# A graph layer's TensorE work cut into 32-column quarters, and its row arithmetic moved to GpSimd

## The chip, the cores and the metric

One core of one Trainium2 chip runs the whole program. The metric is the device time of one execution in microseconds (us). TensorE multiplies, VectorE (DVE), ScalarE (ACT) and GpSimd (POOL) compute element by element, SyncE (SP) issues transfers. Each engine runs its own instructions in the order in which the program lists them, and waits at semaphores for the others.

## What is computed

A graph network of two layers on 50,000 nodes with 160 features each (64 scalars and 32 vectors of 3) and 25,000 edges. Only layer 0 is touched by the change:

```python
row, col = (edge_index[0], edge_index[1])
xj0, xj1 = _split(node_features[col])
m0, m1 = _tp(xj0, xj1, e0, e1, wm000, wm011, wm101, wm110)
d0, d1 = _lin(xj0, xj1, lm0, lm1)
msgs = _merge(m0 + d0, m1 + d1)
agg = jax.ops.segment_sum(msgs, row, num_segments=N)
a0, a1 = _split(agg)
x0, x1 = _split(node_features)
u0, u1 = _tp(x0, x1, a0, a1, wu000, wu011, wu101, wu110)
ud0, ud1 = _lin(x0, x1, lu0, lu1)
return node_features + _merge(u0 + ud0, u1 + ud1)
```

`_tp` is linear in the aggregate, so the kernel computes the update of each edge's message and adds those up by node.

## The kernel before

**Batches.** `layer0_edges` walks 50 batches of 500 edges (4 tiles of 125). For a batch, GpSimd gathers the rows of both end nodes (`gather`, L461), ScalarE cuts and scales them (`part_0`, `edge_copies`, `scale_edges`), TensorE turns them and makes messages in 16 jobs (`prep`, L594, each copied out of the PSUM bank `small` by ScalarE's `prep`, L941), and then the update product runs over 36 slots. The gather of batch b+2, the jobs of batch b+1, the slots of batch b and the sums of batch b-1 run at the same time.

**Slots.** `SLOTS` lists them in groups of nine: `z x0 x1 x0 z x1 x0 x1 x0`. In each slot VectorE multiplies (`multiply`, L765). A z slot fills one of two buffers `pz` with two instructions (L777) from a PSUM ring that TensorE filled (`fill`, L652). An x0 or x1 slot fills `px` (L794). TensorE then sums over the products in units (`contract`, L675): a "w" unit multiplies half a `px` by `w_dir` (L684, 64 columns), a "sel" unit adds up a `pz` (L692, three units of 32 columns). Before sel, GpSimd adds the two halves of `pz` (`z_sums`, L508, L512, three instructions). A z slot may start when the sel units of the z slot two before are done, since there are two `pz`. The z slots are 0, 4, 9, 13, 18, 22, 27 and 31; they are groups g = 0 to 7.

**Order.** Tables of slot numbers set TensorE's order: `W_AT` and `SEL_AT` say in which slot a unit runs, `PREP_AT` gives the slot of each job, `SUM_AT` that of the four sums of the batch before (`sums`, L629: h = 0 and 1 fold the accumulators, L643 and L645, h = 2 and 3 add up equal nodes, L649). ScalarE walks the same tables. `LOW_AT` sets where VectorE makes the low part of an input (`input_low`, L759, L763), for which ScalarE must have copied the high part of job `J_X0` (L965, then L968).

**GpSimd's order in a batch** (`main`, L514): in group g it runs `z_sums(b, g)`. At g = 0 and 1 it also splits the gathered rows of batch b+1, at g = 3 it makes `dup`, and at g = 4, 5, 6, 7 it issues one scatter of batch b-1 (`scatter`, L494, L501) and one pair of gathers of batch b+2 (L463, L465):

```python
                if before and g >= 4:
                    scatter(b - 1, r, g - 4)
                if more2 and g >= 4:
                    gather(b + 2, q, (g - 4,))
```

ScalarE's `main` has, in slot 3, `part_0(b + 1)`, which waits for all gathers of batch b+1, and behind it the copy of sum h = 0:

```python
                if more and j == 3:
                    part_0(b + 1, 1 - q)
```

```python
                for h in range(NSUM):
                    if before and SUM_AT[h] == j:
                        sums(b - 1, 1 - q, h)
```

**Rows.** `rows_of` (VectorE, L796) works out from a count of equal nodes to which row each edge's sum is scattered: three instructions on 125x4 numbers (L800, L804, L809) at slots 21, 22 and 23.

**Widths.** `HALVES` and `SPLIT` cut most products to 64 columns of TensorE. Sel units take 32. The fills of z slots (L663) and the transposes (L591) take the width of their operand as one.

## Time and profile before

| what | value |
| --- | --- |
| median of 3 runs | 5068.29 us (5061.83 to 5074.54) |
| the profiled execution, its time | 5070.88 us |
| the profiled execution, its span | 5068.9 us |
| layer 0's slots (first to last z instruction) | 124.9 to about 3392 us |
| busy in the span: PE, DVE, ACT, POOL | 89%, 82%, 41%, 69% |
| mean granted clock of TensorE | 0.968 |

Busy time is the time in which at least one instruction of an engine was under way. A busy TensorE is not one at its peak. An idle time stands in brackets with what ended it.

### The profile page before, as it was taken

Reading aid. Unit: us, or ns where it says so; the run is one execution under the profiler, and the core shown is the slowest. Engines: PE = TensorE matmul, PEld = TensorE weight load, DVE = VectorE, ACT = ScalarE, POOL = GpSimd, SP = SyncE. Lnnn points to the kernel's source line nnn. Section 1 sums busy time; section 2 is a strip of 40 time slices with the busy share of each in tenths; the row PEclk is TensorE's granted clock in tenths of the full one; section 3 lists DMA queues with packets and bytes.
Section 4 is the critical chain, followed back from the end, with each engine's and each line's share of the span. In section 5 each row is a group of like instructions: output and inputs, shape, how many; then the busy total and the mean of one; then the engine's idle time right before and its main releaser. Section 6 shows DMA issues by size and latency. Waiting matters only on the chain. (4 is left out here: it accounts for less than half of the span.)

```text
span 5068.9 us, 98711 instructions
## 1 busy us (share of the span) xinstructions
PE 4514.9 (89%) x25848; PEld 2269.4 (45%) x25848; DVE 4144.2 (82%) x6126; ACT 2075.1 (41%) x5258; POOL 3514.3 (69%) x2815
## 2 busy tenths in 40 slices
PE   1889999999999998999999999988989999996887
PEld 0333333333333333333333333335756777664665
DVE  2889999999999998999999999976875666664887
ACT  1333333333333333333333333325654444443666
POOL 2578777777787777777777787760006888885666
PEclk9999999999999999999999999999999999998999
DMA  5966677676776676666676777748985666665987
GB/s 144 301 153 154 163 162 157 163 162 154 165 158 158 158 158 152 162 157 159 157 154 155 163 158 160 164 119 249 287 242 92 106 106 106 106 106 126 249 248 209
DMA packets 601078, 836.51 MB, mean 165 GB/s; under 512 B 233571, under 2 KB 526123, under 8 KB 601001
## 3 DMA queue, kind: packets, MB, share of 16 engines
q1 hardware_dynamic: 378920, 748.25, 58.0%
q0 software_dynamic: 214400, 84.80, 12.4%
q10 hardware_dynamic: 7680, 2.54, 0.2%
q8 instruction: 34, 0.56, 0.0%
q14 instruction: 44, 0.35, 0.0%
HBM read 656.29 MB, written 177.06 MB: 164 GB/s over the span
## 5 line engine op out<-in xcount | busy, mean ns | idle before, releaser
L512 POOL TENSOR_TENSOR pz<-pz 128x500 f32<-128x500 f32 x1200 | 1470.3, 1255 | 529.6 <-DVE pz L777 418.5
L684 PE MATMUL acc<-px,w_dir 128*64 128x500 f32 x5600 | 1337.5, 591 | 8.5 <-DVE px L794 8.3
L794 DVE TENSOR_TENSOR px<-sx,a0P 128x1000 f32<-128x1000 f32 x800 | 947.4, 1184 | 24.0 <-DMA sx<-x_rows 19.1
L777 DVE TENSOR_TENSOR pz<-ring,a1T 128x1500 f32<-128x1500 f32 x400 | 686.2, 1716 | 243.0 <-PE acc L692 229.5
L794 DVE TENSOR_TENSOR px<-ring,a1T 128x1000 f32<-128x1000 f32 x600 | 714.7, 1191 | 3.2 <-PE ring L671 1.5
L777 DVE TENSOR_TENSOR pz<-ring,x1T 128x1500 f32<-128x1500 f32 x400 | 683.4, 1709 | 0.0
L684 PEld LDWEIGHTS acc<-px,w_dir 128*64 128x64 f32 x5600 | 391.6, 138 | 524.1 <-issue 432.0
L1526 POOL DMA_INDIRECT xg<-x,idst x200 | 253.6, 1268 | 451.5 <-DMA ef<-in_edge_attr_dram 358.5
L501 POOL DMA_INDIRECT upd<-osum,row x200 | 404.6, 2023 | 142.4 <-issue 87.5
L692 PE MATMUL acc<-pz,sel_w 128*32 128x500 f32 x2400 | 460.6, 630 | 11.0 <-POOL pz L512 11.0
L1535 POOL DMA_INDIRECT agg<-osum,row x200 | 411.0, 2055 | 78.0 <-issue 56.7
L671 PE MATMUL ring<-stk,sel_x 96*64 96x500 bf16 x2400 | 378.8, 394 | 21.6 <-DVE px L794 16.6
L663 PE MATMUL ring<-x0hl,w 128*128 128x500 f32 x800 | 289.2, 443 | 5.7 <-DVE pz L777 3.5
L463 POOL DMA_INDIRECT xs<-in_x_dram,isrc x200 | 249.3, 1246 | 64.5 <-issue 55.3
L465 POOL DMA_INDIRECT xd<-in_x_dram,idst x200 | 242.7, 1214 | 60.9 <-issue 60.9
L1184 PE MATMUL sbank<-w_skip,nT 128*125 128x192 f32 (+2 forms) x1200 | 226.8, 346 | 49.1 <-ACT nT L1192 44.1
L671 PEld LDWEIGHTS ring<-stk,sel_x 96*64 96x64 bf16 x2400 | 113.9, 111 | 317.5 <-issue 213.3
L663 PE MATMUL ring<-a0hl,w 128*128 128x500 f32 x800 | 246.5, 390 | 0.0
L663 PEld LDWEIGHTS ring<-x0hl,w 128*128 128x128 f32 x800 | 119.6, 189 | 267.5 <-issue 101.9
L965 ACT ACTIVATE xeT<-small 128x500 f32<-128x500 f32 x200 | 117.4, 587 | 281.5 <-PE small L591 281.5
L1966 ACT ACTIVATE ob<-z,offz,rsz 125x160 f32<-125x160 f32 x400 | 175.5, 509 | 134.8 <-DVE offz L2046 134.8
L965 ACT ACTIVATE a1T<-small 128x500 f32<-128x500 f32 x150 | 88.1, 587 | 341.7 <-PE small L626 341.7
(216 smaller groups left out, 7856.6 us busy)
## 6 DMA issues: line engine op xcount, KB each, us to landing
sx<-x_rows SPq DMA_DIRECT2D x1600, 250.0 KB
agg<-zero SPq DMA_DIRECT2D x50, 672.0 KB
al<-agg SPq DMA_DIRECT2D x50, 672.0 KB
shT<-unit_by_tile SPq DMA_DIRECT2D x150, 187.5 KB, 4.1
upd<-zero SPq DMA_DIRECT2D x20, 1400.0 KB
xn<-in_x_dram SPq DMA_DIRECT2D x50, 560.0 KB
un<-upd SPq DMA_DIRECT2D x50, 560.0 KB
x<-x1n SPq DMA_DIRECT2D x50, 560.0 KB
```

What stands on the lines that cost most here:

```text
L463: pool.indirect_dma_start(xs[0:P, t, :], None, x, bass.IndirectOffsetOnAxis(ap=isrc[0:P, q, t:t + 1], axis=0)).then_inc(gat[q], 16)
L465: pool.indirect_dma_start(xd[0:P, t, :], None, x, bass.IndirectOffsetOnAxis(ap=idst[0:P, q, t:t + 1], axis=0)).then_inc(gat[q], 16)
L501: pool.indirect_dma_start(upd, bass.IndirectOffsetOnAxis(ap=row[0:P, q, t:t + 1], axis=0), osum[0:P, t, :], None, compute_op=ALU.add).then ...
L512: pool.tensor_tensor(p[:, k, :], p[:, k, :], p[:, 3 + k, :], ALU.add).then_inc(pool_done, 1)
L663: m = pe.matmul(to[:, i, 0:W], wt[:, part, 4 * g:4 * g + 4, :].rearrange("u w v -> u (w v)"), hl[:, q, :], start=(part == 0), stop=(part = ...
L671: m = pe.matmul(to[64 * h:64 * h + 64, i, 0:W], sel[:, at + 64 * h:at + 64 * h + 64], of, start=True, stop=True)
L684: m = pe.matmul(acc0[at, 0:W], w_dir[:, n, :], (px0 if of == "x0" else px1)[:, i, h, :], start=(u in OPENS), stop=(u in CLOSES))
L692: m = pe.matmul(acc1[at, 0:W], sel_w[:, row:row + 32], pz[:, g % 2, k, :], start=(u in OPENS), stop=(u in CLOSES))
L777: dve.tensor_tensor(p[:, 3 * i:3 * i + 3, :], of[:, i, 0:W].unsqueeze(1).to_broadcast([128, 3, W]), by[:, q, :, :], ALU.mult).then_inc(op_ ...
L794: dve.tensor_tensor(to, of, by, ALU.mult).then_inc(op_done, 1)
L1526: pool.indirect_dma_start(xg[0:P, q, t, :], None, x1, at).then_inc(gat[q], 16)
L1535: pool.indirect_dma_start(agg, bass.IndirectOffsetOnAxis(ap=row[0:P, q, t:t + 1], axis=0), osum[0:P, q, t, :], None, compute_op=ALU.add).t ...
```

## The change

- `W_AT`, `SEL_AT`, `SUM_AT`, `PREP_AT` and `LOW_AT` get other numbers. `W_SPLIT` is emptied, so that both units of an x0 or x1 slot run in one slot.
- `QUARTERS` takes the place of `HALVES`, and `SPLIT` gets four parts: spreads (x1 jobs and x1 fills), messages, sums and w units run as 32-column products. The count of products of a batch goes from 236 to 416, and the number of places in TensorE's order at which the width changes from 35 to 18.
- `turn_quarters` makes the transposes of `J_X0`, the three `J_STK` and `J_S` as plain products with the identity, 32 columns each. Only the four edge jobs (`WHOLE_JOBS`) keep whole transposes.
- `rows_of` leaves VectorE. GpSimd runs it as five instructions behind `z_sums` of g = 4.

```diff
-W_AT = {1: 4, 2: 3, 3: 5, 5: 9, 6: 9, 7: 9, 8: 9}
-W_SPLIT = {7: 1, 8: 1}
-SEL_AT = {0: (8, 8, 8), 4: (11, 11, 11)}
+W_AT = {1: 2, 2: 4, 3: 5, 5: 9, 6: 9, 7: 9, 8: 9}
+W_SPLIT = {}
+SEL_AT = {0: (7, 7, 7), 4: (9, 9, 9)}
...
-SUM_AT = [3, 7, 9, 12]
-PREP_AT = [13, 15, 16, 18, 19, 20, 21, 22, 23, 24, 26, 27, 28, 30, 32, 34]
-LOW_AT = [13, 30]
-
-ROW_AT = [21, 22, 23]
+SUM_AT = [3, 7, 10, 13]
+PREP_AT = [14, 16, 17, 18, 19, 20, 20, 21, 22, 23, 24, 25, 27, 31, 32, 34]
+LOW_AT = [14, 27]
+
+WHOLE_JOBS = [4, 5, 6, 7]
...
+        def rows_of(b, q):
+            n = b * 5 + 5
+            hold(pool, cnt_ready, b * T + 2 * T)
+            pool.tensor_scalar(later_[0:P, :], cnt[0:P, :], 1.0, None, ALU.min).then_inc(rows_made, 1)
+            hold(pool, rows_made, n + 1)
+            pool.tensor_tensor(move[0:P, :], later_[0:P, :], gap[0:P, ds(b * T, T)], ALU.mult).then_inc(rows_made, 1)
+            hold(pool, rows_made, n + 2)
+            pool.tensor_tensor(rowf[0:P, :], move[0:P, :], idx_all[0:P, ds(b * T, T)], ALU.add).then_inc(rows_made, 1)
+            hold(pool, rows_made, n + 3)
+            pool.tensor_copy(row_all[0:P, ds(b * T, T)], rowf[0:P, :]).then_inc(rows_made, 1)
+            pool.tensor_copy(row[0:P, q, :], rowf[0:P, :]).then_inc(rows_made, 1)
...
+                if g == 4:
+                    rows_of(b, q)
                 if more2 and g == 4:
...
-        HALVES = (slice(0, 64), slice(64, 128))
-        SPLIT = ((0, 64), (64, P))
+        QUARTERS = tuple(slice(32 * c, 32 * c + 32) for c in range(4))
+        SPLIT = ((0, 32), (32, 64), (64, 96), (96, P))
...
+        def turn_quarters(bank_, srcs, K, ops):
+
+            for t in range(T):
+                for lo in range(0, K, 32):
+                    m = pe.matmul(bank_[lo:lo + 32, t * P:(t + 1) * P], srcs(t)[:, lo:lo + 32], ops[0:P, 0:P], start=True, stop=True)
+            return m
...
-                for h in range(2):
-                    m = pe.matmul(to[64 * h:64 * h + 64, i, 0:W], sel[:, at + 64 * h:at + 64 * h + 64], of,
+                for h in range(4):
+                    m = pe.matmul(to[32 * h:32 * h + 32, i, 0:W], sel[:, at + 32 * h:at + 32 * h + 32], of,
...
-                m = pe.matmul(acc0[at, 0:W], w_dir[:, n, :], (px0 if of == "x0" else px1)[:, i, h, :],
-                              start=(u in OPENS), stop=(u in CLOSES))
+                for r in range(2):
+                    m = pe.matmul(acc0[64 * c + 32 * r:64 * c + 32 * r + 32, 0:W], w_dir[:, n, 32 * r:32 * r + 32],
+                                  (px0 if of == "x0" else px1)[:, i, h, :], start=(u in OPENS), stop=(u in CLOSES))
...
-                dve.scalar_tensor_tensor(out=move[0:P, :], in0=cnt[0:P, :], scalar=1.0, in1=gap[0:P, at],
-                                         op0=ALU.min, op1=ALU.mult).then_inc(rows_made, 1)
...
-                dve.tensor_tensor(row_all[0:P, at], move[0:P, :], idx_all[0:P, at], ALU.add).then_inc(rows_made, 1)
...
-                dve.tensor_copy(row[0:P, q, :], row_all[0:P, at]).then_inc(rows_made, 1)
```

**GpSimd behind the sums of g = 4.** Before, the scatter (L501) and the gathers (L463, L465) come at once:

```order
L512 TENSOR_TENSOR pz<-pz 128x500 x3
L501 DMA upd<-osum,row 50125x160
L463 DMA xs<-in_x_dram,isrc 125x160
L465 DMA xd<-in_x_dram,idst 125x160
L512 TENSOR_TENSOR pz<-pz 128x500 x3
```

and in the changed kernel (`later`, `move`, `rowf` are the steps of `rows_of`):

```order
L526 TENSOR_TENSOR pz<-pz 128x500 x3
L499 TENSOR_SCALAR later<-cnt 125x4
L501 TENSOR_TENSOR move<-later,gap 125x4
L503 TENSOR_TENSOR rowf<-move,idx_all 125x4
L505 COPY row_all<-rowf 125x4
L506 CAST row<-rowf 125x4
L515 DMA upd<-osum,row 50125x160
L465 DMA xs<-in_x_dram,isrc 125x160
L467 DMA xd<-in_x_dram,idst 125x160
L526 TENSOR_TENSOR pz<-pz 128x500 x3
```

Five small instructions now stand between the sums and all that follows on GpSimd.

**TensorE from the sel units of g = 0 to the job `J_X0` (slots 7 to 14).** Before (L692 sel, L671 x1 fill, L649 sums h = 2 and 3, L684 w units, L663 z fill, L591 the transposes of `xs`):

```order
L692 MATMUL acc<-pz,sel_w 32x500 x3
L671 MATMUL ring<-stk,sel_x 64x500 x4
...
L684 MATMUL acc<-px,w_dir 64x500 x8
L663 MATMUL ring<-x0hl,w 128x500 x2
L663 MATMUL ring<-a0hl,w 128x500 x2
L692 MATMUL acc<-pz,sel_w 32x500 x3
...
L684 MATMUL acc<-px,w_dir 64x500 x2
L591 MATMUL small<-ident,xs 64x125 x4
```

and now:

```order
L716 MATMUL acc<-pz,sel_w 32x500 x3
L694 MATMUL ring<-stk,sel_x 32x500 x8
L708 MATMUL acc<-px,w_dir 32x500 x16
L716 MATMUL acc<-pz,sel_w 32x500 x3
...
L686 MATMUL ring<-x0hl,w 128x500 x2
L686 MATMUL ring<-a0hl,w 128x500 x2
L708 MATMUL acc<-px,w_dir 32x500 x4
L694 MATMUL ring<-stk,sel_x 32x500 x8
...
L708 MATMUL acc<-px,w_dir 32x500 x4
L614 MATMUL small<-ident,xs 32x125 x8
```

The sel units of g = 1 moved ahead of the z fill, and the job `J_X0` has one more pair of w units and one more x1 fill ahead of it.

## Rows read from the trace of the kernel before

**Rows 1.** Page, costliest groups: busy, mean ns, idle before and its releasers

```profile
L777 DVE TENSOR_TENSOR pz<-ring,a1T 128x1500 f32<-128x1500 f32 x400 | 686.2, 1716 | 243.0 <-PE acc L692 229.5
```

**Rows 2.** Waits of ten batches (1000 to 1652 us): total us, times, longest

```profile
ACT parts L972 <- DMA xd<-in_x_dram,idst: 59.3, 10, 7.9
...
DVE pz L777 <- PE acc L692: 43.2, 30, 5.2
...
PE small L643 <- ACT accs L1012: 23.6, 8, 3.9
```

**Rows 3.** Timeline of DVE, slots 9 to 18 of one batch: start us, us

```profile
1530.35 1.72 DVE L777 TENSOR_TENSOR pz<-ring,a1T 128x1500 f32<-128x1500 f32 x1 [4.08 <-PE acc L692]
...
1537.29 1.72 DVE L777 TENSOR_TENSOR pz<-ring,a1T 128x1500 f32<-128x1500 f32 x1 [0.29 <-PE acc L692]
...
1540.67 0.67 DVE L763 TENSOR_TENSOR x0hl<-small,x0hl 64x500 fp32r<-64x500 f32 x1
1541.37 1.20 DVE L794 TENSOR_TENSOR px<-ring,a1T 128x1000 f32<-128x1000 f32 x1
...
1547.43 1.71 DVE L777 TENSOR_TENSOR pz<-ring,x1T 128x1500 f32<-128x1500 f32 x1
```

**Rows 4.** Timeline of POOL, groups g = 4 to 7 of the same batch

```profile
1549.32 3.69 POOL L512 TENSOR_TENSOR pz<-pz 128x500 f32<-128x500 f32 x3 [3.70 <-DVE pz L777]
...
1584.04 1.22 POOL L465 DMA_INDIRECT xd<-in_x_dram,idst  x1 [0.30 <-issue]
```

**Rows 5.** Timeline of all engines, up to slot 9 of the next batch

```profile
1587.22 3.66 POOL L512 TENSOR_TENSOR pz<-pz 128x500 f32<-128x500 f32 x3 [1.96 <-DMA upd<-osum,row]
...
1591.11 0.71 ACT L972 ACTIVATE parts<-xs 125x384 bf16<-125x384 f32 x1 [7.45 <-DMA xd<-in_x_dram,idst]
1591.73 0.42 ACT L1012 ACTIVATE accs<-small 125x320 f32<-125x320 f32 x1
...
1592.44 0.48 PE L643 MATMUL small<-fold,acc0T 128*64 128x64 f32 x4 [3.39 <-ACT accs L1012]
...
1593.70 1.89 PE L692 MATMUL acc<-pz,sel_w 128*32 128x500 f32 x6
...
1595.79 1.72 DVE L777 TENSOR_TENSOR pz<-ring,a1T 128x1500 f32<-128x1500 f32 x1 [4.69 <-PE acc L692]
```

**Rows 6.** Windows: PE, PEld, DVE, ACT, POOL busy, then the granted clock, DMA share, GB/s

```profile
1592.40:1595.50 3.10, 3.06 (x22) 1.26 (x22) 0.00 (x0) 2.21 (x6) 3.10 (x4) 0.51 0.56 172
```

**Rows 7.** Timeline of PE, slots 9 to 14 of the first batch

```profile
1531.52 3.52 PE L684 MATMUL acc<-px,w_dir 128*64 128x500 f32 x16
1534.97 0.72 PE L663 MATMUL ring<-x0hl,w 128*128 128x500 f32 x2
...
1536.06 1.04 PE L692 MATMUL acc<-pz,sel_w 128*32 128x500 f32 x6
1537.03 0.76 PE L649 MATMUL small<-accs,eq 125*64 125x160 f32 x8
...
1538.67 0.59 PE L591 MATMUL small<-ident,xs 125*64 125x125 f32 x4
1539.18 0.61 PE L671 MATMUL ring<-stk,sel_x 96*64 96x500 bf16 x4
1539.63 1.85 PE L684 MATMUL acc<-px,w_dir 128*64 128x500 f32 x8
```

**Rows 8.** Groups of POOL by form: small instructions

```profile
L1995 POOL TENSOR_TENSOR rsz<-vez,half 125x4 f32<-125x4 f32 x100 | 104.8, 1048 | 18.4 <-POOL vez L1993 18.2 <-DVE al L2028 0.2
...
L1993 POOL TENSOR_SCALAR vez<-mvz 125x4 f32<-125x4 f32 x100 | 23.1, 231 | 15.5 <-DVE mvz L2041 14.1 <-issue 0.7 <-ACT ob L1966 0.7
...
L540 POOL MEMSET one<- 128x1 f32 x1 | 0.1, 98 | 0.0
```

**Rows 9.** Groups of DVE by form, 500 to 2000 us (23 batches)

```profile
L809 DVE CAST row<-row_all 125x4 int32 x23 | 16.9, 736 | 0.0
...
L804 DVE TENSOR_TENSOR row_all<-move,idx_all 125x4 f32 x23 | 3.4, 147 | 0.0
```

More of the change, by code:

```diff
@@ L205, in layer0_edges @@
     move = sb("move", [128, T])
+    later_ = sb("later", [128, T])
+    rowf = sb("rowf", [128, T])
     row = sb("row", [128, 2, T], I32)
@@ L496, in scatter @@
                 pool.wait_ge(zeroed, n_zeroed)
-                hold(pool, rows_made, b * 3 + 6)
+                hold(pool, rows_made, b * 5 + 10)
                 hold(pool, job_done, sum_no(b, 3) + 1)
@@ L615, in prep @@
                 hold(pe, job_done, job_no(b, J_STK + 2) + 1)
-                for c in HALVES:
+                for c in QUARTERS:
                     m = pe.matmul(bk[c, 0:W], sel_rep[:, c], stk[:, q, k, :], start=True, stop=True)
@@ L619, in prep @@
                 hold(pe, job_done, job_no(b, J_S) + 1)
-                for c in HALVES:
+                for c in QUARTERS:
                     pe.matmul(bk[c, 0:W], msg_a[:, c], xeT[:, 0, :], start=True, stop=False)
-                for c in HALVES:
+                for c in QUARTERS:
                     m = pe.matmul(bk[c, 0:W], msg_s[:, c], xpeT[:, :], start=False, stop=True)
             else:
-                for c in HALVES:
+                for c in QUARTERS:
                     m = pe.matmul(bk[c, 0:W], msg_k[:, c], xeT[:, 1 + j - J_A1, :], start=True, stop=True)
@@ L701, in main @@
                         fill(b, q, r)
-                for n in range(J_X1):
+                for n in WHOLE_JOBS:
                     if more and PREP_AT[n] == j:
@@ L710, in main @@
                         sums(b - 1, 1 - q, h)
-                for n in range(J_X1, NPREP):
-                    if more and PREP_AT[n] == j:
+                for n in range(NPREP):
+                    if more and n not in WHOLE_JOBS and PREP_AT[n] == j:
                         prep(b + 1, 1 - q, n)
@@ L794, in multiply, with main @@
             dve.tensor_tensor(to, of, by, ALU.mult).then_inc(op_done, 1)
-        def rows_of(b, q, step, first):
-            at, n = ds(b * T, T), b * 3 + 3
-            if step == 0:
-                dve.wait_ge(cnt_ready, b * T + 2 * T)
-                dve.scalar_tensor_tensor(out=move[0:P, :], in0=cnt[0:P, :], scalar=1.0, in1=gap[0:P, at],
-                                         op0=ALU.min, op1=ALU.mult).then_inc(rows_made, 1)
-            elif step == 1:
-                dve.wait_ge(rows_made, n + 1)
-                dve.tensor_tensor(row_all[0:P, at], move[0:P, :], idx_all[0:P, at], ALU.add).then_inc(rows_made, 1)
-            else:
-                if not first:
-                    dve.wait_ge(osum_free, b)
-                hold(dve, rows_made, n + 2)
-                dve.tensor_copy(row[0:P, q, :], row_all[0:P, at]).then_inc(rows_made, 1)
-        def main(b, q, more=True, first=False):
+        def main(b, q, more=True):
             dve.wait_ge(job_done, job_no(b, NPREP - 1) + 1)
@@ L814, in main @@
                 multiply(b, q, j)
-                if j in ROW_AT:
-                    rows_of(b, q, ROW_AT.index(j), first)
                 if j in LOW_AT and more:
@@ L933, in _ @@
         dve.wait_ge(u_out, 160)
-        main(0, 0, first=True)
+        main(0, 0)
         sweep(dve, main)
```

13 lines of the change are left out of this document (6 added, 7 removed).

## The prediction

> **What bounds the kernel now.** Start with the costliest groups: VectorE's z instruction sat idle 229.5 us for a TensorE product of line 692, the sel units [rows 1]. Read alone, that says that TensorE is late, which the change would cure. The list of waits shows what TensorE itself waited for. In ten batches, VectorE waited 43.2 us for sel units, TensorE 23.6 us for ScalarE's copy `accs`, and ScalarE's `part_0` 59.3 us for the gathers, once in every batch [rows 2]. So the sel units are late because something else is.
>
> The timeline gives the whole loop. Slot 9 of a batch begins at 1530.35 [rows 3] and slot 18 ends so that GpSimd's sums of g = 4 start at 1549.32 [rows 4]: 18.97 us. GpSimd then runs g = 4 to 7 with their scatters and gathers and ends its last gather at 1584.04 + 1.22 = 1585.26: 35.94 us [rows 4]. ScalarE's `part_0` starts at 1591.11, when the rows have landed (5.85 us), the copy `accs` at 1591.73 (0.62), TensorE's sums h = 1 at 1592.44 (0.71), the sel units of g = 0 at 1593.70 (1.26), and slot 9 of the next batch at 1595.79 (2.09) [rows 5]. The sum is 65.44 us, the period of a batch. At no point of this loop is there slack: GpSimd had waited 3.70 us for VectorE's slot 18, TensorE 3.39 us for ScalarE, and VectorE 4.69 us for TensorE [rows 4, 5]. VectorE, between slot 18 and slot 9, has those 4.69 us to spare, and TensorE has its 3.39 us. A second way to the sel units, GpSimd's own sums of g = 0, ends at 1587.22 + 3.66 = 1590.88, 2.8 us earlier [rows 5], so it does not bind. The question is what the change does to this loop.
>
> **GpSimd's five instructions.** They stand behind the sums of g = 4, in the 35.94 us, and everything behind them on that queue is later by their full time: four scatters, eight gathers, the sums of g = 5, 6 and 7. The trace has one small arithmetic instruction on GpSimd of this size, 231 ns, and one of two inputs with 1048 ns, which raises to a power [rows 8]. The simplest small instruction takes 98 ns [rows 8]. A wait of GpSimd for its own last result costs 18.2 us in 100 times, 0.18 each [rows 8], and there are three. I take 0.23 for the minimum, 0.2 for each of the two products and sums, because the 1048 ns belong to a power and the 231 ns are nearest, and 0.1 for each of the two copies: 0.23 + 0.4 + 0.2 + 3 x 0.18 = 1.37, and as consecutive instructions overlap a little, **1.3 us** in each batch. Bounds: five times 98 ns and the waits, 1.0; with 1048 ns for both products, 0.23 + 2.1 + 0.2 + 0.54 = 3.1.
>
> The Trainium skill, GPSIMD Engine Reference (Engine selection), advises against this very move: elementwise work with two inputs is about two times slower on GpSimd than on VectorE. No row here shows it for such small operands; VectorE's own sum of 125x4 took 147 ns [rows 9]. By the page it would be 0.29 on GpSimd, the term 1.5 and the sum below 9 us higher.
>
> **VectorE's three instructions** go. The costliest, the copy, took 736 ns [rows 9]. They ran at slots 21 to 23, in the part where VectorE has 4.69 us to spare, so they are worth nothing in the loop: **0**. If GpSimd were no bound, this would be up to some 1.5 us in each batch. The same cover hides whatever moves between slot 18 and slot 9: the sel units of g = 5 to 7 that now stand earlier and may hold up TensorE's fills until GpSimd has done its sums. That too would have to exceed 4.69 us plus the 1.3 by which the landing is later.
>
> **Sums h = 1** now issue twice as many products of half the width. Four column groups at once stream the same columns as two did, so only the number of instructions grows. They took 1.26 us [rows 5]. Bounds: 0, and 1.26 if instructions are the limit. The sel units take six device instructions in 0.97 us in three column groups [rows 7], so groups run side by side; I take **+0.1**.
>
> **Slots 9 to 18.** Slot 13 waited 0.29 us for sel units [rows 3] that now stand ahead of the z fill: that wait goes. But the job `J_X0` moves from slot 13 to 14, and VectorE's low part waits for it. It started at 1538.67 and the low part at 1540.67 [rows 3, 7]. Ahead of it now stand one more pair of w units, a quarter of the 3.45 us from 1531.52 to 1534.97, 0.86, and one more x1 fill, 1539.63 - 1539.18 = 0.45 [rows 7]. The job itself becomes four tiles of 125 columns of float32 products, as many columns as one pair of w units, 0.86 in place of 0.51 [rows 7]. Fewer changes of width give back some of it: the sel units took 1537.03 - 1536.06 = 0.97 against 0.86 for a pair that streams as long [rows 7], 0.11 for the two changes around them, and there are two fewer on this stretch. Low part ready: 1540.67 + 0.86 + 0.45 + 0.35 - 0.11 = 1542.2. VectorE gets there at 1537.00 (slot 13 without its wait) + 3.26 + 1.2 = 1541.4 and ends the low part at 1542.9; before, it was through both slot 14 and the low part at 1541.37 + 1.20 = 1542.6 [rows 3]. **+0.3**, with bounds of -0.4 (no wait at either place) and +0.9 (twice the delay).
>
> The Trainium skill, TensorEngine Tiling (Array Packing), Key Properties, says that a change of tiling mode drains TensorE. That is the rule that speaks for this change, as there are 17 changes fewer in a batch. The 0.11 us for two agree with it in kind. Were the whole 17 x 0.055 = 0.9 us on the loop, the sum below would fall by 44 us; I count only the two that are.
>
> **Sum.** 1.3 + 0 + 0.1 + 0.3 = 1.7 us in each batch whose period goes through the gathers; of 50 batches the first and the last two do not, 47 periods: 80 us. The last batches run without gathers and are bound by VectorE, which loses its three instructions: -2. So the profiled execution of 5070.9 us becomes 5149. It stood 2.6 us above the median, so against the median 5068.3 the forecast is **5146 us**, 1.5% slower.
>
> **The rivals.**
>
> A, faster: the stretch from landing to slot 18 shrinks by more than GpSimd adds. The place is TensorE behind its 3.39 us of idleness. The six sel instructions there lasted 1.89 us and elsewhere 1.04 [rows 5, 7], and the granted clock of that stretch was 0.51, the lower level of 1.2 GHz [rows 6], after 3.39 us without a product. If its denser instructions or another position of the wait keep it at 2.4 GHz, sums and sel take about 0.6 + 0.9 less together, and with the 0.29 of slot 13 and no new wait for the low part it gives 1.3 - 1.5 - 0.3 = -0.5 a batch, 5044 us. It decides once more than 1.3 us are saved there. For it: the clock falls just there. Against it: the gathers now land later still, so the idle time in front of the sums should grow. If against my reading TensorE is the bound everywhere, all of the 229.5 us could go: 4840 us. The 3.39 us of TensorE waiting in the middle speak against that.
>
> B, hidden landing: the time from the last gather's issue to `part_0` is 5.85 us [rows 4, 5], on queues shared with VectorE's loads. If other transfers set the landing rather than the issue, the 1.3 us vanish in it, and 0.4 a batch stays: 5085 us. Against it: the later scatter and gather instructions are issued one by one without a wait.
>
> C, quarters do not run four abreast. Then x1 fills take 0.86 for 0.45, the sums double, and the low part comes still later: 1.7 + 1.2 + 2 x 0.43 + 0.5 = 4.3 a batch, 5268 us. Three abreast is seen, four is not.
>
> That the change does not do what it says is ruled out for the widths (TensorE's order has 18 changes for 35); whether they were worth anything is the forecast's own question.
>
> **How the numbers follow.** About 0.3%, 15 us, is what a measurement can tell from no change. The forecast gets 0.66, A 0.14, B 0.12, C 0.08. Of the forecast all but a little lies above 5083, of B rather more than half. So slower 0.78, same 0.08, faster 0.14. The range goes up by the bounds of the terms (1.9 + 0.4 + 0.6 = 2.9 a batch gives 5203) and down towards A, leaving out most of A and all of C: 5050 to 5205.
>
> **What would show each step.** Right: in the timeline of GpSimd some 1.3 us between the sums of g = 4 and the first scatter, and from there no idle time up to the last gather; `part_0` still waiting for gathers in all batches; TensorE idle ahead of h = 1 for 3 us or more; a period near 67.1 us; VectorE's wait in front of slot 9 grown to 6 us or more. Wrong: a period under 65.4, slot 9 without a wait, small GpSimd instructions of 0.5 us and more, or VectorE waiting mainly for fills or for `small`.

## The result and the profile after

The changed kernel takes **5164.26 us** (median of 4 runs, 5159.86 to 5173.48) against 5066.45 us (4 runs, 5061.83 to 5074.54) before: a ratio of 1.0184, 95% interval 1.0168 to 1.0199. It is slower. The profiled execution has a span of 5162.0 us against 5068.9, at a mean granted clock of 0.969 against 0.968.

The page's shares and costliest groups of the changed kernel (busy us, mean ns of one, idle time before and its releasers; L801 is the z instruction that was L777, L716 the sel units that were L692, L526 the sums that were L512):

```profile
PE 4540.8 (88%) x40348; PEld 2490.6 (48%) x40348; DVE 4095.8 (79%) x5976; ACT 2078.6 (40%) x5258; POOL 3570.0 (69%) x3065
...
q8 instruction: 334, 5.47, 0.5%
...
L801 DVE TENSOR_TENSOR pz<-ring,a1T 128x1500 f32<-128x1500 f32 x400 | 685.7, 1714 | 231.6 <-PE acc L716 139.3
L818 DVE TENSOR_TENSOR px<-ring,a1T 128x1000 f32<-128x1000 f32 x600 | 714.7, 1191 | 123.0 <-PE ring L694 123.0
...
L686 PE MATMUL ring<-x0hl,w 128*128 128x500 f32 x800 | 290.2, 444 | 61.4 <-issue 52.1
```

Read against [rows 1], this looks like a success: VectorE's wait for sel units fell from 229.5 to 139.3 us. But 123.0 us in front of the x1 products (waiting for the x1 fills, L694) and 92.2 us in front of the z products (waiting for the z fills) are new, so VectorE waits more than before. The last row shows a wait that no semaphore explains, and the line of queue 8 (instructions: packets, MB, share) belongs to it; before, that line was "34, 0.56".

Where the loop got longer stands in GpSimd's timeline, groups g = 4 to 7 of one batch (start us, us). It answers to [rows 4]:

```profile
1590.78 3.69 POOL L526 TENSOR_TENSOR pz<-pz 128x500 f32<-128x500 f32 x3 [4.92 <-DVE pz L801]
1594.45 0.24 POOL L499 TENSOR_SCALAR later<-cnt 125x4 f32<-125x4 f32 x1
1594.95 0.20 POOL L501 TENSOR_TENSOR move<-later,gap 125x4 f32<-125x4 f32 x1 [0.26 <-POOL later L499]
1595.39 0.20 POOL L503 TENSOR_TENSOR rowf<-move,idx_all 125x4 f32<-125x4 f32 x1 [0.25 <-POOL move L501]
1595.83 0.18 POOL L505 COPY row_all<-rowf 125x4 f32 x1 [0.23 <-POOL rowf L503]
1595.97 0.18 POOL L506 CAST row<-rowf 125x4 int32<-125x4 f32 x1
1597.78 2.07 POOL L515 DMA_INDIRECT upd<-osum,row  x1 [1.63 <-PE small L607]
...
1606.85 2.02 POOL L515 DMA_INDIRECT upd<-osum,row  x1 [0.20 <-issue]
...
1628.75 1.22 POOL L467 DMA_INDIRECT xd<-in_x_dram,idst  x1 [0.30 <-issue]
```

The five instructions take 1594.45 to 1596.15, 1.7 us. Behind them GpSimd stands idle for another 1.63 us before the scatter, where every other scatter follows its sums by 0.20 us. The releaser that is named, a TensorE transpose, is of another job: it raises the same semaphore as job `J_X0`, for which GpSimd waits at this place and which was done by 1582. Experiments 1 to 4 come back to it.

The rest of the loop, to slot 9 of the next batch (TensorE, then VectorE), answers to [rows 5]:

```profile
1634.97 0.43 PE L666 MATMUL small<-fold,acc0T 128*32 128x64 f32 x8 [2.84 <-ACT accs L1018]
...
1636.01 1.08 PE L716 MATMUL acc<-pz,sel_w 128*32 128x500 f32 x3
```

```profile
1638.09 1.72 DVE L801 TENSOR_TENSOR pz<-ring,a1T 128x1500 f32<-128x1500 f32 x1 [3.89 <-PE acc L716]
```

ScalarE's `part_0` still waits for the gathers once in each batch. The list of waits over the same ten batches as in [rows 2] (us, times, longest):

```profile
ACT parts L978 <- DMA xd<-in_x_dram,idst: 67.6, 10, 7.6
...
DVE pz L801 <- PE acc L716: 30.6, 19, 4.2
...
DVE px L818 <- PE ring L694: 25.3, 19, 2.0
...
PE small L666 <- ACT accs L1018: 23.1, 9, 3.2
```

So the loop is the one that the prediction followed. Worked out from the start times in the timelines, as means over batches 4 to 45, its steps in us are (from the start of one to the start of the next, where no end is named):

| step | before | after |
| --- | --- | --- |
| slot 9 to GpSimd's sums of g = 4 | 19.37 | 19.25 |
| sums of g = 4 to the first scatter | 3.87 | 6.94 |
| first scatter to the end of the last gather instruction | 33.16 | 32.16 |
| from there to `part_0` (landing) | 4.25 | 4.65 |
| `part_0` to slot 9 | 4.54 | 3.86 |
| period | 65.2 | 66.9 |

Layer 0, from the first z instruction to the last, took 3391.8 - 124.9 = 3266.9 us before and 3469.4 - 126.2 = 3343.2 now: **76.3 of the 93.1 us** that the span grew by. The other 15.5 us lie behind the last z instruction (1677.1 to 1692.6 us), in code that the change leaves alone, and 1.3 ahead of the first. In the profiled executions of the experiments that last part took anything between 1677 and 1697 us with the same code in it. I count it as spread between programs; why it is so wide stays open. Below, "layer 0" is always this stretch of one profiled execution, while times and ratios come from all executions. The executions of one kernel lie mostly within 15 us of their median (28 at most), so a difference in layer 0 of less than some 15 us says little by itself.

### The profile page after: what moved, and what is told of

Read it like the earlier page. It is cut to its first block and busy times, and to the rows that moved or that the text cites. A ratio compares the mean times of both kernels' runs of the same rounds, so it can differ in the third digit from the quotient of the medians.

```text
span 5162.0 us, 128030 instructions
## 1 busy us (share of the span) xinstructions
PE 4540.8 (88%) x40348; PEld 2490.6 (48%) x40348; DVE 4095.8 (79%) x5976; ACT 2078.6 (40%) x5258; POOL 3570.0 (69%) x3065
## 3 DMA queue, kind: packets, MB, share of 16 engines
q0 software_dynamic: 214400, 84.80, 12.3%
q8 instruction: 334, 5.47, 0.5%
## 5 line engine op out<-in xcount | busy, mean ns | idle before, releaser
L526 POOL TENSOR_TENSOR pz<-pz 128x500 f32<-128x500 f32 x1200 | 1477.6, 1263 | 477.5 <-DVE pz L801 383.5
L708 PE MATMUL acc<-px,w_dir 128*32 128x500 f32 x11200 | 1420.0, 594 | 15.8 <-issue 11.9
L801 DVE TENSOR_TENSOR pz<-ring,a1T 128x1500 f32<-128x1500 f32 x400 | 685.7, 1714 | 231.6 <-PE acc L716 139.3
L818 DVE TENSOR_TENSOR px<-ring,a1T 128x1000 f32<-128x1000 f32 x600 | 714.7, 1191 | 123.0 <-PE ring L694 123.0
L708 PEld LDWEIGHTS acc<-px,w_dir 128*32 128x32 f32 x11200 | 469.6, 111 | 496.6 <-issue 389.3
L801 DVE TENSOR_TENSOR pz<-ring,x1T 128x1500 f32<-128x1500 f32 x400 | 683.1, 1708 | 0.0
L716 PE MATMUL acc<-pz,sel_w 128*32 128x500 f32 x2400 | 496.0, 608 | 17.7 <-POOL pz L526 17.7
L694 PE MATMUL ring<-stk,sel_x 96*32 96x500 bf16 x4800 | 471.1, 387 | 21.2 <-DVE px L818 11.6
L686 PE MATMUL ring<-x0hl,w 128*128 128x500 f32 x800 | 290.2, 444 | 61.4 <-issue 52.1
L694 PEld LDWEIGHTS ring<-stk,sel_x 96*32 96x32 bf16 x4800 | 158.8, 98 | 286.1 <-issue 212.8
L465 POOL DMA_INDIRECT xs<-in_x_dram,isrc x200 | 250.8, 1254 | 65.3 <-issue 61.9
```

The lines of the kernel that those rows point to most:

```text
L465: pool.indirect_dma_start(xs[0:P, t, :], None, x, bass.IndirectOffsetOnAxis(ap=isrc[0:P, q, t:t + 1], axis=0)).then_inc(gat[q], 16)
L526: pool.tensor_tensor(p[:, k, :], p[:, k, :], p[:, 3 + k, :], ALU.add).then_inc(pool_done, 1)
L686: m = pe.matmul(to[:, i, 0:W], wt[:, part, 4 * g:4 * g + 4, :].rearrange("u w v -> u (w v)"), hl[:, q, :], start=(part == 0), stop=(part = ...
L694: m = pe.matmul(to[32 * h:32 * h + 32, i, 0:W], sel[:, at + 32 * h:at + 32 * h + 32], of, start=True, stop=True)
L708: m = pe.matmul(acc0[64 * c + 32 * r:64 * c + 32 * r + 32, 0:W], w_dir[:, n, 32 * r:32 * r + 32], (px0 if of == "x0" else px1)[:, i, h, :] ...
L716: m = pe.matmul(acc1[at, 0:W], sel_w[:, row:row + 32], pz[:, g % 2, k, :], start=(u in OPENS), stop=(u in CLOSES))
```

## The experiments

Three readings were to be told apart: that GpSimd's five instructions cost what the change costs, by their place on a queue without slack; that the quarters on TensorE cost it; and that the landing of the gathers sets the period, whenever GpSimd issues them.

### 1 to 4: the two halves of the change, and the place of the row arithmetic

`e1_rows_ahead`, on the changed kernel:

```diff
             for g in range(GROUPS):
+                if g == 4:
+                    rows_of(b, q)
                 z_sums(b, g)
...
-                if g == 4:
-                    rows_of(b, q)
```

> The changed kernel with the five row instructions put ahead of the sums of g = 4, where GpSimd idles for 4 to 5 us, instead of behind them. Theory (the loop through the gathers is the bound, and the step from the sums of g = 4 to the first scatter, 6.94 us against 3.87 before, is its new cost): that step returns to 3.87 us, and the period of a batch falls from 66.86 by 2 to 3 us, less what VectorE's new waits for fills take once the loop lets go: 5020 to 5070 us. Rival (the quarters of TensorE, with VectorE's new waits for fills at slots 23 and 25, are what made it slower): the period stays within 0.5 us, 5140 to 5165 us.

`e2_rows_alone`: the kernel before, with nothing but the row arithmetic on GpSimd, behind the sums of g = 4.

```diff
-ROW_AT = [21, 22, 23]
...
+                if g == 4:
+                    rows_of(b, q)
```

> The kernel before with the row instructions alone moved to GpSimd behind the sums of g = 4; TensorE unchanged. Theory: the step from the sums to the first scatter goes from 3.87 to 6.9 us, VectorE loses 0.9 us that it had to spare, and the period rises by 2 to 3 us: 5160 to 5210 us, slower than the whole change. Rival (the row instructions cost only their own 1.0 us of busy time): 5110 us. Rival (the quarters made it slower): within 10 us of the kernel before.

`e3_quarters_alone`: the changed kernel, with the rows back on VectorE at slots 21 to 23.

```diff
+ROW_AT = [21, 22, 23]
...
-                if g == 4:
-                    rows_of(b, q)
```

> The changed kernel with the row instructions back on VectorE at slots 21 to 23. Theory: the loop is the one of before less what the sums and sel units behind ScalarE's copy gained (about 0.5 us), but VectorE now has its row instructions and its new waits for fills on top: period 64.2 to 65.5, 5020 to 5080 us. Rival (quarters are the loss): 5130 us or more.

`e4_rows_behind`: the changed kernel, the rows behind the first pair of gathers.

```diff
-                if g == 4:
-                    rows_of(b, q)
...
                     gather(b + 2, q, (g - 4,))
+                if g == 4:
+                    rows_of(b, q)
```

> The changed kernel with the row instructions behind the first gather of g = 4, so that the seven semaphore waits of the first scatter and gather follow the long sums again. If the 1.5 us of idle time in front of the first scatter are those waits, worked off one by one because nothing long runs ahead of them, the scatter again starts 0.2 us after the sums and the row instructions cost about 1.8 us where they now stand: 5100 us, 60 less than the change. If the 1.5 us are a price of a transfer behind a small instruction or a wait for something else, they stay at a later place or at the same one: 5155 to 5170 us.

Measured; layer 0 as the difference to the 3266.9 us of the kernel before; the steps as in the table above. Each ratio is to the kernel before on the same chip, where that took 5066.45 us beside the changed kernel, 5084.19 beside `e1` to `e4`, 5079.52 beside `e5` to `e8`, and 5074.54 beside `e9` to `e12`; so ratios are compared across the experiments, not microseconds:

| kernel | us | ratio (interval) | layer 0 | sums to scatter | scatter to last gather | landing | period |
| --- | --- | --- | --- | --- | --- | --- | --- |
| changed | 5164.26 | 1.0184 (1.0168 to 1.0199) | +76.3 | 6.94 | 32.16 | 4.65 | 66.9 |
| `e1_rows_ahead` | 5117.55 | 1.0069 (1.0051 to 1.0087) | +32.8 | 3.88 | 33.40 | 4.88 | 65.8 |
| `e2_rows_alone` | 5129.04 | 1.0088 (1.0066 to 1.0109) | +45.2 | 6.94 | 32.11 | 2.43 | 66.1 |
| `e3_quarters_alone` | 5130.51 | 1.0087 (1.0062 to 1.0111) | +53.7 | 3.87 | 33.57 | 4.52 | 66.3 |
| `e4_rows_behind` | 5131.21 | 1.0098 (1.0076 to 1.012) | +60.4 | 3.87 | 34.0 | 4.85 | 66.4 |

- **GpSimd's place accounts for half or more.** The same five instructions, moved to a place where GpSimd waits anyway, give back 1.15% of 1.84%. Alone, on the kernel before, they cost 0.88%.
- **TensorE's half of the change accounts for the rest.** It is called "the quarters" here, but it is the widths, the plain transposes and the new tables of slots together, and no run separates them. Without a single instruction more on GpSimd it costs 0.87%. The prediction had +0.4 a batch for all of TensorE's part; here it is 1.1. Experiment 6 shows what half of it was.
- **The landing holds in part.** With the rows alone the landing fell from 4.25 to 2.43 us, so of 3.07 us more on GpSimd only 0.9 reached the period. In the other kernels it lay between 4.5 and 4.9. What sets it, no run separates.

The expectations fared worse than the prediction. By their ratios, on the base of 5066 us, the four are 5101, 5111, 5111 and 5116 us. `e1_rows_ahead` and `e3_quarters_alone` lie between theory and rival. `e2_rows_alone` has the time of the rival that counts only the instructions' own, although its scatter moved by the full 3.07 us, as the theory had it. `e4_rows_behind` has the scatter 0.2 us behind the sums, as expected, but is 16 us over its 5100.

The rows cost 3.07 us in front of the scatter, whichever widths TensorE has, and only 1.7 of it are the instructions. With the rows ahead, GpSimd's timeline reads:

```profile
1568.11 0.24 POOL L499 TENSOR_SCALAR later<-cnt 125x4 f32<-125x4 f32 x1 [2.02 <-ACT junk L1039]
...
1569.62 0.18 POOL L506 CAST row<-rowf 125x4 int32<-125x4 f32 x1
1569.92 3.69 POOL L526 TENSOR_TENSOR pz<-pz 128x500 f32<-128x500 f32 x3
1573.80 2.06 POOL L515 DMA_INDIRECT upd<-osum,row  x1 [0.19 <-issue]
```

and with the rows behind the gathers:

```profile
1586.96 1.22 POOL L467 DMA_INDIRECT xd<-in_x_dram,idst  x1 [0.30 <-issue]
1588.21 0.26 POOL L499 TENSOR_SCALAR later<-cnt 125x4 f32<-125x4 f32 x1
...
1589.77 0.18 POOL L506 CAST row<-rowf 125x4 int32<-125x4 f32 x1
1589.98 3.71 POOL L526 TENSOR_TENSOR pz<-pz 128x500 f32<-128x500 f32 x3
1593.88 2.05 POOL L515 DMA_INDIRECT upd<-osum,row  x1 [0.19 <-issue]
```

A scatter right behind the sums starts 0.2 us after them; the scatter behind the five small instructions starts 1.6 us after them. The scatter and the waits in front of it are the same ones in both; in between, five instructions of 0.2 us replaced one piece of 3.7 us.

The trace has GpSimd's waits one by one (`hold`, L141). Eight stand in front of the first scatter: five for the buffers into which the gathers write, three for the scatter (zeroed rows, `row`, `osum`). In the kernel before they pass between 1549.45 and 1550.38, while the first of the three sums runs (1549.32 to 1550.58). In the changed kernel they pass between 1595.94 and 1596.81, none takes longer than 0.16 us, and the last is through 0.67 us after the last small instruction. From there to the start of the scatter it is another 0.97 us. Behind the sums too the scatter starts only 0.8 to 1.1 us after the last record of GpSimd's sequencer in front of it (batches 4 to 45 of the kernel before and of `e4_rows_behind`), but there the sums run on meanwhile. So the 1.63 us are 0.67 of waits and 0.97 of a scatter getting under way. Long sums hide both, and short instructions hide neither.

### 5: `part_0` later

If ScalarE's copy `accs` is late only because it stands behind `part_0` in slot 3, `part_0` might go behind the sums. `e5_part0_later` does that to the kernel before, `e6_ahead_part0_later` to `e1_rows_ahead`:

```diff
-                if more and j == 3:
-                    part_0(b + 1, 1 - q)
...
-                if more and j == SCALE_AT:
-                    scale_edges(b + 1, 1 - q)
                 for h in range(NSUM):
                     if before and SUM_AT[h] == j:
                         sums(b - 1, 1 - q, h)
+                if more and j == 7:
+                    part_0(b + 1, 1 - q)
...
+                if more and j == 10:
+                    scale_edges(b + 1, 1 - q)
```

> The kernel before with ScalarE's part_0 moved from slot 3 to slot 7, behind its copies of sums h = 0 and 1 (part_1 and edge_copies at slot 8, scale_edges at slot 10), and GpSimd's split_x, split_rest and edge_products one group later. So sums h = 1 and the sel units of g = 0 no longer wait for the gathers. Theory (the loop through the gathers sets the period): VectorE's wait in front of slot 9, 3.5 us in the mean, goes, the period falls from 65.2 to between 61 and 63 us, 100 to 200 us faster than before. Rival (TensorE is the bound and its wait for the copy only shows where it has slack): the period stays above 64.7 us, less than 20 us gained.

> The changed kernel with the row instructions ahead of the sums of g = 4 and the same move of part_0. Theory: off the loop, the period is set by VectorE (59 to 60 us of instructions) and TensorE (some 59 us and, in every second batch, the 2 us at the top of its loop); 60.5 to 62.5 us, at or below the other kernel with part_0 later. Rival (the quarters cost TensorE time everywhere): 1% or more slower than the other kernel with part_0 later.

Measured: 5294.49 us, 1.0409 (1.0378 to 1.044), and 5300.32 us, 1.0435 (1.0412 to 1.0458). Both miss. The waits of VectorE over the same ten batches of `e5_part0_later` name what took over:

```profile
DVE x0hl L763 <- ACT x0hl L968: 33.2, 10, 3.9
...
DVE pz L777 <- PE acc L692: 12.3, 19, 1.1
```

The wait for sel units is gone from slot 9 (0.1 us on average; 12.3 us in all slots of the ten batches, 43.2 in [rows 2]), and VectorE waits 3.3 us a batch for the copy of job `J_X0`, as ScalarE now does the edge scaling of some 5 us just ahead of it. Taking a wait away by moving some 7 us of ScalarE's work moved it to the next place at which ScalarE has to be in time. In this kernel VectorE's cast of experiment 6 also took 4.2 to 4.3 us in 44 of 50 batches; `e6_ahead_part0_later`, which has no cast on VectorE, is as slow, and there VectorE waits 5.0 us a batch for the same copy.

### 6: the cast

In `e3_quarters_alone` VectorE's int32 cast of 125x4 numbers took 4478 ns on average over the ten batches, and 736 ns before [rows 9]. `e7_quarters_cast_early` moves the three row instructions one slot up:

```diff
-ROW_AT = [21, 22, 23]
+ROW_AT = [20, 21, 22]
```

> The quarters with the row instructions on VectorE at slots 20, 21 and 22 in place of 21, 22 and 23. With them at 21 to 23 the last one, a cast of 125x4 numbers, lasted 4.4 us in every batch and ended with GpSimd's sums; one slot earlier GpSimd issues transfers. If the cast waits for GpSimd's arithmetic, it lasts 0.15 us again and the kernel is 20 to 45 us faster than with the rows at 21 to 23. If it waits for its data, it stays over 3 us and so does the time.

Measured: 5110.19 us, 1.0059 (1.0035 to 1.0082), layer 0 +26.8, period 65.7. The groups of VectorE by form, 1000 to 1652 us (the trace has nine of `e3_quarters_alone`'s ten), first that kernel, then this one:

```profile
L818 DVE CAST row<-row_all 125x4 int32 x9 | 40.3, 4478 | 0.0
```

```profile
L818 DVE CAST row<-row_all 125x4 int32 x10 | 5.3, 532 | 0.0
```

All three instructions moved, but only the cast changed its length by more than 0.1 us. Layer 0 became 26.9 us shorter. What it stood behind is seen in `e3_quarters_alone`, VectorE and then GpSimd:

```profile
1589.21 1.20 DVE L803 TENSOR_TENSOR px<-ring,a1T 128x1000 f32<-128x1000 f32 x1 [0.16 <-PE ring L679]
1590.33 4.42 DVE L818 CAST row<-row_all 125x4 int32 x1
1594.67 1.18 DVE L803 TENSOR_TENSOR px<-sx,a0P 128x1000 f32<-128x1000 f32 x1
```

```profile
1589.78 1.22 POOL L466 DMA_INDIRECT xd<-in_x_dram,idst  x1 [0.30 <-issue]
1591.03 3.69 POOL L513 TENSOR_TENSOR pz<-pz 128x500 f32<-128x500 f32 x3
1594.91 2.03 POOL L502 DMA_INDIRECT upd<-osum,row  x1 [0.19 <-issue]
```

The cast ends at 1594.75, the sums at 1594.72. But it did not begin beside the sums. It began 0.55 us into the issue of the last gather in front of them (1589.78 to 1591.00), and the sums follow that gather 0.03 us later. The casts of three kernels, all batches:

| kernel | the cast begins, us after the start of a gather's instruction | it lasts | casts |
| --- | --- | --- | --- |
| before | 0.302 to 0.326 | 0.15 us | 41 |
| before | 0.328 to 0.336 | 4.6 us, to the end of the sums | 5 |
| `e3_quarters_alone` | 0.340 to 0.587 | 4.4 to 4.6 us, to the end of the sums | 46 |
| `e7_quarters_cast_early` | 0.674 to 0.706, the first gather of a pair | 0.51 to 0.54 us, to the end of that gather | 46 |

The remaining four casts of each kernel begin beside no gather and are short. Three of them, before and in `e3_quarters_alone`, begin in the middle of a sum and last 0.16 to 0.37 us, at most to the end of that one sum. So the expectation had the wrong partner. The cast does not wait out the arithmetic that it begins beside. If it begins more than 0.33 us into the issue of a gather, it is held until GpSimd pauses: 0.3 us lie between the two gathers of a pair, but only 0.03 between the last gather and the sums. The Trainium skill, SBUF — State Buffer, "SBUF: two separate sides", says that VectorE, in a two-port mode or with two inputs in SBUF, and GpSimd share a pair of ports as an exclusive lock, held for a whole instruction by whoever starts first. That GpSimd's gather started first and the cast was held agrees. That the lock passes on to the three sums, and that a cast at 0.30 to 0.33 us still gets through, the page does not give; whether this cast is in a two-port mode, no trace shows. The quarters change nothing in this by themselves: they shift VectorE against GpSimd by some tenths of a microsecond, and the cast, which in 41 of 46 batches had come just in time, now came too late in every one.

In layer 0 of the profiled executions, half of what `e3_quarters_alone` cost belongs to this meeting (53.7 and 26.8 us). By the ratios it is a third (0.87% and 0.59%, some 14 us, where 20 to 45 were expected), and their intervals overlap; what is certain is the length of the cast. With the rows out of VectorE's way (`e1_rows_ahead`) or early (`e7_quarters_cast_early`) the quarters cost 0.69% and 0.59%. The changed kernel's own +76.3 us in layer 0 is then close to the rows alone and the quarters with an early cast, 45.2 + 26.8 = 72.0; the ratios add up less well, 0.88% + 0.59% = 1.47% of 1.84%.

### 7: the length of TensorE's loop

TensorE's unexplained wait of 52.1 us ("issue") stands at the first product of each pass of its loop over two batches but the first:

```profile
1684.38 1.04 PE L716 MATMUL acc<-pz,sel_w 128*32 128x500 f32 x6
1687.62 0.71 PE L686 MATMUL ring<-x0hl,w 128*128 128x500 f32 x2 [2.21 <-issue]
```

Queue 8 moved 334 packets and 5.47 MB of instructions in the changed kernel, and 34 and 0.56 MB before. The quarters raise the products of a batch from 236 to 416, so the body of the loop is longer. `e8_long_loop` makes the kernel before issue the same instructions from a body of four batches, 11 passes:

```diff
-        sweep(pe, main)
+        with pe.Fori(0, (NB - 6) // 4) as i:
+            main(4 * i + 1, 1)
+            main(4 * i + 2, 0)
+            main(4 * i + 3, 1)
+            main(4 * i + 4, 0)
+        main(NB - 5, 1)
...
```

> The kernel before with TensorE's loop holding four batches instead of two: same instructions in the same order, 11 passes of some 264 KB instead of 23 of 132 KB. If a loop body over a certain size between 132 and 211 KB is fetched anew in every pass, the instruction queue carries some 3 MB more and TensorE idles about 2 us at the top of each pass, 11 times; of that at most 22 us, and with the 3.4 us it has to spare rather 0 to 10 us, show in the time. If the changed kernel's 300 further instruction packets have another cause, the queue stays at 0.56 MB.

Measured: 5098.94 us, 1.0035 (1.0023 to 1.0047), layer 0 +28.5. From its page:

```profile
q8 instruction: 197, 3.23, 0.3%
...
L663 PE MATMUL ring<-x0hl,w 128*128 128x500 f32 x800 | 292.2, 447 | 35.4 <-issue 30.6
```

The waits stand at the top of ten passes, 2.2 to 3.9 us each. Layer 0 grew by 28.5 us in the profiled execution, but that was the slowest of nine. Over all of them the kernel is 0.35% slower, 18 us, which is less than 2 us a pass; 0 to 10 had been expected, 22 at most. So a loop whose body has to be fetched again lets TensorE stand for 2 to 4 us a pass, and here more than half of that shows in the time. The Trainium skill, Runtime: NRT & Kernel Launch, "Instruction fetch mechanics", says that a taken branch whose target is not in the buffer stalls for a fetch; this agrees.

Then the loop written out should give the quarters their 52 us back. `e9_quarters_unrolled` does it to `e7_quarters_cast_early`, `e12_after_unrolled` to the changed kernel:

```diff
-        sweep(pe, main)
+        for b in range(1, NB - 1):
+            main(b, b % 2)
```

> The quarters alone (row instructions on VectorE at slots 20 to 22) with TensorE's loop written out in full. If the fetch at the top of the pass is what the quarters cost, the 0.6% go and the kernel is level with the one before or up to 0.5% faster; if four column groups or the new positions cost it, it stays 0.4% or more slower.

> The changed kernel with TensorE's loop written out in full, so that it is never taken back; the instructions of a batch and their order are the same. If the 52 us of idle time in front of the first z fill of a pass come from fetching the loop body anew after the jump, they go, and of them what the loop through the gathers does not hide shows: 10 to 40 us less, 5120 to 5155 us. Rival (any instruction stream over the size stalls as often, jump or not): no gain, or a loss.

Measured: 5133.01 us, 1.0117 (1.01 to 1.0133), layer 0 +51.3; and 5160.12 us, 1.0169 (1.0152 to 1.0186), layer 0 +80.1. The waits are gone; the row of `e12_after_unrolled` that had 52.1 us of issue:

```profile
L686 PE MATMUL ring<-x0hl,w 128*128 128x500 f32 x800 | 289.3, 443 | 7.2 <-DVE px L819 3.2 <-DVE pz L802 1.9 <-PEq L766 0.4
```

Yet `e12_after_unrolled` is no faster than the changed kernel beyond the intervals, and `e9_quarters_unrolled` is slower than the kernel that it was made from (their intervals do not meet). Written out, queue 8 still brings 4.51 MB in 275 packets, but no wait shows for it. In `e7_quarters_cast_early` the batches with a fetch had a landing of 4.43 us, and the others 5.53; written out, both have 5.1 to 5.5, and slots 9 to 18 take 0.4 us more. `e9_quarters_unrolled` also ran at a lower clock (0.960 to 0.963 on average, for 0.965 to 0.972), whose share is not separated. In `e12_after_unrolled` the landing fell from 4.65 to 3.86 us, while slots 9 to 18 rose by 0.26 and the way from `part_0` to slot 9 by 0.56; the period stayed 66.9. A stall of TensorE in one place was paid back in another. Why is open. For the changed kernel it follows that taking its 52 us of fetch away gains nothing that can be measured.

### 8: the copy ahead of the gathers

`e5_part0_later` moved too much. In `e10_copy_first` only the comparison of indices (`equal`, from slot 10 to 2) and the copies of the sums go ahead of `part_0`, which stays in slot 3. `e10_copy_first` is the kernel before with that; `e11_all_copy_first` is the changed kernel with that, with the rows ahead of the sums of g = 4, and with TensorE's loop written out.

```diff
+                if j == 2:
+                    equal(b, q, not before)
...
-                if more and j == 3:
-                    part_0(b + 1, 1 - q)
...
                 for h in range(NSUM):
                     if before and SUM_AT[h] == j:
                         sums(b - 1, 1 - q, h)
+                if more and j == 3:
+                    part_0(b + 1, 1 - q)
...
-                if j == 10:
-                    equal(b, q, not before)
```

> The kernel before with two steps of ScalarE in another place: its copy of sums h = 0 ahead of part_0 in slot 3, and equal in slot 2 in place of slot 10, where ScalarE waits for the gathers. TensorE's sums h = 1 no longer wait for the gathers, ScalarE's work behind them is 2 us shorter. Theory: the sel units of g = 0 are early, the wait in front of slot 9 goes, but TensorE's sums h = 2 still wait for the copy of h = 1 behind part_0, so 1 to 3 us of the 3.5 are gained: 50 to 140 us faster. Rival (another wait of ScalarE or the gathers takes its place, as when part_0 was moved to slot 7): no change or slower.

> The changed kernel with the row instructions ahead of the sums of g = 4, the same two steps of ScalarE moved, and TensorE's loop written out. Sums h = 2 stand at slot 10 here, behind the w units and the sel units of g = 1, so that they hold up less. Theory: the fastest of all, 2 to 4% faster than before (4880 to 4980 us). Rival: the job of x0 at slot 14 is the next bound, as ScalarE's scaling stands ahead of it; then within 1% of before.

Measured: 5037.49 us, 0.993 (0.9913 to 0.9947), and 5029.39 us, 0.9921 (0.9898 to 0.9944). **Both beat both kernels**, and their intervals overlap. The gain is smaller than either theory had (50 to 140 us, and 2 to 4%); for `e11_all_copy_first` the rival's "within 1% of before" came out. TensorE's half of the change shows no gain on top here either. Layer 0 is shorter by 50.6 and 45.7 us, the periods are 64.0 and 64.2. In ScalarE's timeline of `e10_copy_first` the copy now stands ahead of the wait for the rows:

```profile
1637.19 0.42 ACT L1012 ACTIVATE accs<-small 125x320 f32<-125x320 f32 x1
1637.50 0.74 ACT L972 ACTIVATE parts<-xs 125x384 bf16<-125x384 f32 x1
```

In `e10_copy_first` the way from `part_0` to slot 9 fell from 4.54 to 3.23 us. The gain is 1.2 us a batch and not the whole of VectorE's 3.5 in front of slot 9 (2.3 remain), because the next link is close behind: in [rows 5] GpSimd's own sums of g = 0 ended 2.8 us ahead of the sel units, and they stand behind the last gather on its queue. In the waits of ten batches of `e10_copy_first` the sel units are late to VectorE 39 times, for 41.9 us, 3.7 at most, where [rows 2] had 30 times, 43.2 and 5.2; and TensorE's loading of sel weights waits 22.4 us for GpSimd, 3.0 before:

```profile
DVE pz L777 <- PE acc L692: 41.9, 39, 3.7
...
PEld acc L692 <- POOL pz L512: 22.4, 33, 1.1
```

The clock rose as well, to 0.975 and 0.982 from 0.968. The share of that in the gain is not separated.

## Why the prediction was right, by its steps

The forecast was 5146 us, with 5050 to 5205; 5164.26 came. Its sum for layer 0 was 80 - 2 = 78 us; layer 0 grew by 76.3. The 18 us between forecast and result are the 15.5 us of the stretch behind layer 0 and small differences.

The loop and the direction were understood. That the sum fits so well is luck. The forecast per batch was 1.3 + 0.1 + 0.3 = 1.7. Measured are +3.07 (sums of g = 4 to the first scatter), -1.00 (scatter to last gather), +0.40 (landing), -0.68 (`part_0` to slot 9) and -0.12 (slots 9 to 18), which is again 1.7. The largest term was too small by 1.8 us, two others had the wrong sign, and what made up for it was in no term. The text's own bound of 3.1 for the first term came true, but the range counted only 1.9 for it; 3.1 beside the other terms as they stood would have given some 5230 us, outside the range.

- **The loop**: right. `part_0` waits for the gathers in all ten batches, TensorE stands idle ahead of h = 1 (2.84 us in the batch shown), and more on GpSimd's queue lengthens the period. Removing it from there (`e1_rows_ahead`) brings 1.15% of 1.84% back.
- **GpSimd's five instructions**, "1.3 us": mis-sized. The first three took 0.24, 0.20 and 0.20, near what was drawn from [rows 8] (the sum of 125x4 numbers took 0.147 on VectorE, so 1.4 times and not twice that), the two copies 0.18 and not 0.1, the three waits 0.23 to 0.26 and not 0.18: 1.7 us in all. What the step lacked was the 1.4 us by which the scatter then started later behind them, as its waits and its start were no longer hidden. It was counted at the price of the instructions, and not at what they do to the next one.
- **"Everything behind them on that queue is later by their full time"**: wrong. Of the 3.07, 1.0 us returned between scatter and last gather. In front of a batch's second scatter, which waits for the first one to land, GpSimd stood idle for 1.14 us on average before and stands 0.20 now. Issued later, the first scatter lands sooner after its issue: within 9.1 us in all 42 batches, where in 32 it had taken longer and GpSimd had waited for it. That is rival B's mechanism, a landing set by something else than the issue, on another transfer. In `e2_rows_alone` the landing shortened by another 1.8 us as B had it; in the changed kernel it did not. B's reason, queues shared with VectorE's loads, is not in the page: the gathers go by the software queue q0 and the loads by q1.
- **Sums h = 1**, "+0.1": wrong in sign. From the start of h = 1 to the sel units it takes 0.69 us for 0.93, and the whole way from `part_0` to slot 9 3.86 for 4.54. The granted clock there is 0.51, as it was [rows 6]; so this is not rival A's clock. Fewer changes of width are the likely reason; that was not tried apart.
- **Slots 9 to 18**, "+0.3": -0.1. The wait in slot 13 went from 0.53 to 0.03 us on average, and the one for the low part rose from 0.20 to 0.64. Both mechanisms were there as described; their prices nearly cancel.
- **TensorE's half as a whole**, which the terms of 0.1 and 0.3 amount to (0.4 x 47 = 19 us, 0.4%): too low for that half by itself. Alone it costs 0.59% to 0.87%, with the cast that is held as one part of it. In the changed kernel this part does not arise, since the cast has left VectorE. The other 27 to 33 us of layer 0 lie where the prediction did not look: in `e7_quarters_cast_early` and `e1_rows_ahead` the landing is 0.7 and 0.6 us longer than before and the stretch from scatter to last gather 0.2, while slots 9 to 18 are 0.3 and 0.2 shorter. Why is not settled; taking the fetches away did not bring them back, and widths and slot tables were not tried apart.
- **Rival A** fell: the clock stayed low in that stretch (0.51 from 1634.97 to 1638.09), and slot 9 still waits. **Rival C** fell: the eight products of an x1 fill take as long as four did, 1683.11 to 1683.54 in the changed kernel, 0.43 us for 0.45 [rows 7].
- **The signs**: the period came to 66.9, for 67.1. Two signs failed. TensorE's idle time ahead of h = 1 was to be 3 us or more; it fell from 2.62 to 2.11 on average, with 3 or more in 10 of 42 batches. VectorE's wait in front of slot 9 was to grow to 6 us or more, and fell from 3.5 to 2.5 on average. It is shared out to the fills now: 2.57 us a batch for x1 fills from slot 22 on, and 1.15 for the z fill of slot 0. VectorE's waits fill up what the loop leaves; their place says little on what the loop is.

## What to carry to other kernels

Small instructions that are put on an engine's queue between work and a transfer cost more than their own time: here 1.7 us of arithmetic made the scatter 3.1 us later, because long instructions had hidden the transfer's waits and its start. At a place where the engine waited anyway the same instructions cost nearly nothing (`e1_rows_ahead` beside `e7_quarters_cast_early`, 0.69% and 0.59%). Follow the loop through all engines before you widen or cut the work of the one that a wait names: the wait for TensorE here was ended by a copy on ScalarE that stood behind a wait for a transfer, and moving two small pieces of ScalarE's work gave 0.7%, where 180 more products a batch gave nothing that can be measured. And when a schedule shifts, look for short instructions of VectorE that come to begin during a gather that GpSimd issues with long work right behind it.

## What was not expected of the hardware

- A VectorE cast of 125x4 numbers that began 0.328 us or more after the start of a GpSimd gather's instruction was held until GpSimd's next pause, up to 4.6 us, through three sums behind the gather; one that began at 0.326 us or less took 0.15 us. In the kernel before that happened to 5 casts of 50 (4.62 us at 2015.79, beside sums that ended at 2020.37), in `e3_quarters_alone` to 46.
- TensorE's loop of 23 passes brought 5.47 MB of instructions in place of 0.56, some 0.2 MB a pass, and a wait of 1.9 to 2.9 us at the top of each pass but the first. With the shorter body of the kernel before nothing is fetched again.
- Behind five GpSimd instructions of 0.2 us a scatter starts 1.6 us later, behind the long sums 0.2: eight waits that are all fulfilled take 0.9 us to pass, and a scatter starts 0.8 to 1.1 us after the last record in front of it.
- What follows layer 0 takes 1677 to 1697 us with the same code, program by program.
